# A mixture-of-experts kernel: the second bias gets its own semaphore and a later place in the queue, and one low part a place further ahead on VectorE

## The chip, the cores and the metric

One core of a Trainium2 chip. Its engines are TensorE (PE; PEld is its weight load), VectorE (DVE), ScalarE (ACT), GpSimd (POOL) and SyncE (SP, which here only issues DMAs). The metric is the device time of one execution in microseconds (us), the median over several runs.

## What is computed

A block of a language model: embedding rows are gathered, a causal attention layer and then a mixture-of-experts layer are added. The expert layer, cut to what matters here:

```python
xf = layernorm(h).reshape(N, D)                  # N = 4096 tokens, D = 256
top1 = argmax(softmax(xf @ wg), axis=-1)         # one of E = 8 experts for each token
# rank within the expert; at most 641 rows for each expert (capacity), the rest dropped
eb = buf[:E * capacity].reshape(E, capacity, D)
h1 = gelu(einsum('ecd,edf->ecf', eb, W1) + b1[:, None, :])   # F = 1024
y  = einsum('ecf,efd->ecd', h1, W2) + b2[:, None, :]         # b2: the second bias
out = h + where(valid, y[slot], 0) * combine_weight
```

## The kernel before

The program has two phases. The attention phase works through 16 groups of 256 tokens, routes each token and scatters its row (256 values, its weight, mean, reciprocal deviation and token number; 260 in all) into a table in DRAM, `slots`, ordered by expert. The expert phase then handles the eight experts one after the other.

Every engine has its own instruction stream, written by hand in program order; semaphores tie the streams together (`then_inc` on the instruction that ends, `wait_ge` ahead of the one that needs it). Nothing is reordered on an engine: what stands behind a waiting instruction waits too.

For an expert, the rows are loaded as five tiles of 128 rows (`xs`) and two extra rows (`xe`), and its second bias, spread over 128 partitions, as `b2t`. There are two sets of each, for even and odd experts. Then:

- DVE normalises the tiles (`normalise`, L1311 to L1319; L1318 is the instruction), into `xn`, and the extra rows into `xne`.
- PE turns them (transposes) in three steps (`turn`, L1234 to L1248): tiles 0 and 1, tiles 2 and 3, then tile 4 with the extra rows.
- A matrix product in full precision is made of three passes over a high and a low part. ACT copies each turned pair rounded, as `xh` (`turned`, L1190), and DVE makes the low part `xl` from it (`turned`, L1327 to L1332; L1330).
- The up product (PE, L1278) comes in 16 units: eight of 384 columns (tiles 0 to 2), which need the low parts of the first two turns, then eight of 258 columns. Each unit has six matmuls. ACT makes the gelu of a unit (L1218) and its rounded copy `hh` (L1211), DVE the low part `hl` (L1378). Among the first units' low parts DVE also adds the weighted bias to the rows (`add_bias`, L1321 to L1325): this is the only reader of `b2t`.
- The down product (PE, L1297) takes each tile in 24 matmuls. The extra row is done on DVE (`acc`, L1366 and L1369) and summed by PE in L1290. DVE finishes the tiles (L1350), and POOL scatters them to the output.

For experts 1 to 7 the normalising, the turns and the low parts are made while the expert before is in work. For expert 0 they stand alone at the start of the phase. There SP issues, when the last row has been scattered: three loads of expert 0's tiles (0 and 1, 2 and 3, 4; L1139), its extra rows (L1129), its bias (L1130), then tiles, extra rows and bias of expert 1 (`load_rows`), then the weights of expert 2. Tile 4, the extra rows and the bias count on one semaphore, `d_first[2]`, up to 48, on which the normalisation of tile 4 waits. From expert 1 on the tiles, extra rows and bias count on `d_xs`, and each normalisation waits for all three.

DVE's order for expert 0 (L1337 to L1343): normalise tiles 0 to 3, low part of the first turn, normalise tile 4 and the extra rows, low part of the second turn, of the third turn. PE's: turn 0, turn 1, six stand-in matmuls (`idle_work`, L1253), the first up unit, turn 2 (L1282), the other units.

Of the kernel before, what the change touches and what calls it, by code (L numbers as in the profile page):

```python
# [21 lines left out]
P = 128  # L22
# [39 lines left out]
def wait(engine, semaphore, value):  # L62

    if isinstance(value, int) and value <= 0:
        return
    engine.wait_ge(semaphore, value)
# [985 lines left out]
def expert_phase(nc, sb_in, sem, v):  # L1052
# [12 lines left out]
    TURNS = NX // 2  # L1065
# [11 lines left out]
    with ExitStack() as scope:  # L1077
# [17 lines left out]

        d_xs = [sem(f"d_xs{q}") for q in range(2)]
        d_first = [sem(f"d_first{r}") for r in range(TURNS)]
        d_out = [sem(f"d_out{j}") for j in range(NX)]
        e_turn, e_up, e_down = sem("e_turn"), sem("e_up"), sem("e_down")
        a_xh, a_weh, a_gelu, a_hh = (sem("a_" + n) for n in ("xh", "weh", "gelu", "hh"))  # L1100
# [4 lines left out]
        def row_of(e, j):  # L1105
            return xe[e.slot][:, :] if j == EXTRA else xs[e.slot][:, j, :]

        def expert(n, off):
            if isinstance(n, int) and not 0 <= off < E:
                return None  # L1110
            return Turn(n, off, 2)
# [6 lines left out]
        def sync(sp):  # L1118

            def rows_of(e):  # L1120
                return slots[bass.ds(e.times(SL), ROWS), :]

            def load_rows(e):
                sp.dma_start(xs[e.slot][:, :, :], rows_of(e)[0:NT * P].rearrange("(p j) c -> p j c", j=NT)
                             ).then_inc(d_xs[e.slot], 16)
                load_extra(e, d_xs[e.slot])

            def load_extra(e, done):
                sp.dma_start(xe[e.slot][:, :], rows_of(e)[NT * P:ROWS]).then_inc(done, 16)  # L1129
                sp.dma_start(b2t[e.slot][:, :], b2[bass.ds(e.times(1), 1), :].to_broadcast([P, D])).then_inc(done, 16)  # L1130

            sp.wait_ge(d_rows, 16 * NG)
            for i in range(RING):
                sp.wait_ge(d_slot[i], 16 * GB * NG // RING)
            first = expert(0, 0)
            tiles = rows_of(first)[0:NT * P].rearrange("(p j) c -> p j c", j=NT)
            for r in range(TURNS):
                js = slice(2 * r, min(2 * r + 2, NT))
                sp.dma_start(xs[0][:, js, :], tiles[:, js, :]).then_inc(d_first[r], 16)  # L1139
            load_extra(first, d_first[TURNS - 1])  # L1140
            load_rows(expert(0, 1))

            def step(n, i):
                e, e2 = expert(n, i), expert(n, i + 2)
                if e2:

                    hold(sp, a_weh, e.times(PIECES, PIECES))
                    hold(sp, v_wel, e.times(PIECES, PIECES))
                    for k in range(KC):
                        load_half[0](sp, e2.times(1), e2.slot, k)  # L1150
                    hold(sp, v_acc, e.times(FC, FC))
                    for k in range(KC):
                        load_half[1](sp, e2.times(1), e2.slot, k)
                    for j in range(NX):
                        hold(sp, d_out[j], e.times(16, 16))
                    load_rows(e2)

            steps(sp, step)
            for j in range(NX):
                sp.wait_ge(d_out[j], 16 * E)  # L1160
# [143 lines left out]
        def vector(dve):  # L1304
            def split(e, c):
                q = e.slot
                wait(dve, a_weh, e.times(PIECES, c + 1))
                dve.tensor_tensor(wl[q][:, c * PC:(c + 1) * PC], raw[q][:, c * PC:(c + 1) * PC],  # L1308
                                  wh[q][:, c * PC:(c + 1) * PC].bitcast(F32), ALU.subtract).then_inc(v_wel, 1)

            def normalise(e, j):  # L1311

                row = row_of(e, j)
                if e.off == 0:
                    dve.wait_ge(d_first[j // 2], 48 if j // 2 == TURNS - 1 else 16)
                wait(dve, d_xs[e.slot], e.round(48, 48) if e.slot else e.round(48))
                wait(dve, e_turn, e.times(TURNS))
                dve.tensor_scalar(xne[:, :] if j == EXTRA else xn[:, j, :], row[:, 0:D], row[:, D + 1:D + 2],  # L1318
                                  row[:, D + 2:D + 3], ALU.subtract, ALU.mult).then_inc(v_exn, 1)  # L1319

            def add_bias(e, j):  # L1321

                row = row_of(e, j)
                dve.scalar_tensor_tensor(out=row[:, 0:D], in0=b2t[e.slot][0:row.shape[0], :], scalar=row[:, D:D + 1],
                                         in1=row[:, 0:D], op0=ALU.mult, op1=ALU.add).then_inc(v_b2, 1)  # L1325

            def turned(e, r):  # L1327
                wait(dve, a_xh, e.times(TURNS, r + 1))
                at, to = turn_columns(r)
                dve.tensor_tensor(xl[e.slot][:, :, at:to],  # L1330
                                  turn_bank[r % 2][:, 0:KC * (to - at)].rearrange("p (k t) -> p k t", k=KC),
                                  xh[e.slot][:, :, at:to].bitcast(F32), ALU.subtract).then_inc(v_xl, 1)  # L1332

            e0 = expert(0, 0)
            for c in range(PIECES):
                split(e0, c)
            for j in range(4):  # L1337
                normalise(e0, j)
            turned(e0, 0)
            normalise(e0, 4)  # L1340
            normalise(e0, 5)
            turned(e0, 1)
            turned(e0, 2)  # L1343

            def finish(e, s, j):
                row = row_of(e, j)
                wait(dve, e_down, e.times(NX, s + 1))
                wait(dve, v_b2, e.times(NX, j + 1))
                wait(dve, d_out[j], e.times(16))
                dve.scalar_tensor_tensor(out=ys[j][:, :], in0=down_bank(j)[0:row.shape[0], 0:D],  # L1350
                                         scalar=row[:, D:D + 1], in1=row[:, 0:D],
                                         op0=ALU.mult, op1=ALU.add).then_inc(v_ys, 1)

            def extra_hidden(e):
                wait(dve, v_hl, e.times(NU, NU))
                dve.tensor_tensor(gx[:, :], hh[:, :, NT * P].bitcast(F32), hl[:, :, NT * P].bitcast(F32), ALU.add
                                  ).then_inc(v_gx, 1)

            def extra_products(e, first, last):

                rest = raw[e.slot][:, KC * F:].rearrange("p (c d) -> p c d", c=FC)
                wait(dve, v_gx, e.times(1, 1))
                for c in range(first, last):
                    if c == 0:
                        wait(dve, e_down, e.times(NX, DOWN.index(EXTRA) + 1 - NX))
                        dve.tensor_scalar(acc[:, :], rest[:, 0, :], gx[:, 0:1], None, ALU.mult).then_inc(v_acc, 1)  # L1366
                    else:
                        wait(dve, v_acc, e.times(FC, c))
                        dve.scalar_tensor_tensor(out=acc[:, :], in0=rest[:, c, :], scalar=gx[:, c:c + 1], in1=acc[:, :],  # L1369
                                                 op0=ALU.mult, op1=ALU.add).then_inc(v_acc, 1)  # L1370

            def step(n, i):
                e, e1 = expert(n, i), expert(n, i + 1)
                for u in range(NU):
                    half, f = divmod(u, FC)
                    at, to = HALF[half]
                    wait(dve, a_hh, e.times(NU, u + 1))
                    dve.tensor_tensor(hl[:, f, at:to], gl[u % 4][:, 0:to - at], hh[:, f, at:to].bitcast(F32), ALU.subtract  # L1378
                                      ).then_inc(v_hl, 1)
                    if 2 <= u < 2 + NX:  # L1380
                        add_bias(e, u - 2)
                    if e1 and u >= NU - NX:
                        normalise(e1, u - NU + NX)
                extra_hidden(e)
                pieces = iter(range(PIECES))
                for s, j in enumerate(DOWN):
                    if e1:
                        for _ in range((2, 2, 2, 2, 0, 0)[s]):
                            split(e1, next(pieces))
                    finish(e, s, j)  # L1390
                    if e1 and s < TURNS:
                        turned(e1, s)
                    if s < 3:
                        extra_products(e, (0, 3, 6)[s], (3, 6, 8)[s])

            steps(dve, step)
# [27 lines left out]
```

## Time and profile before

| | us |
|---|---|
| median of three runs | 589.43 |
| the three runs | 586.78, 589.53, 589.43 |
| the profiled execution, its span | 590.8 |
| its attention phase, to the last scattered row's issue | about 320 |
| its expert phase | about 270 |

The profile is of one execution. PE is busy for 93% of its span, DVE for 75%, ACT for 56%. In the timeline a line gives the start, the busy time, the engine and source line, the operation, the tile written and the tiles read; in brackets stands how long the engine was idle ahead of it and what ended that. In the chain of work that ended last each line has a start, a time and what it was spent on. The table of stretches gives the busy time of each engine with its number of instructions, the TensorE clock that was granted (1.00 is 2.4 GHz, 0.50 is 1.2 GHz), the share of the DMA engines' time and the rate.

### The profile page before, as it was taken

What the parts mean: (1) busy time and instruction counts of PE and PEld (TensorE: products, weight loads), DVE (VectorE), ACT (ScalarE), POOL (GpSimd) and SP (SyncE); (2) the same over time, 40 slices, a digit from 0 to 9 for tenths busy, and PEclk for the clock granted to TensorE, in tenths of its full rate; (3) what the DMA queues carried; (4) which work ended last, traced back from release to release, by engine and by line L of the source; (5) the groups of instructions that cost most, each with busy time, mean ns of one, the idle gap of its engine ahead of it and who ended that gap; (6) DMA issues with size and microseconds to landing.
All of it is one profiled execution on the core that took longest, in us unless ns stands there. A gap on an engine that the chain in (4) does not pass through costs nothing.

```text
span 590.8 us, 14237 instructions
## 1 busy us (share of the span) xinstructions
PE 549.1 (93%) x5173; PEld 468.8 (79%) x5179; DVE 444.5 (75%) x1196; ACT 328.8 (56%) x728; POOL 261.3 (44%) x346
## 2 busy tenths in 40 slices
PE   6986989999999999998889899999999999999992
PEld 4765777777877788785554799999999999999991
DVE  7444678889999999988646396968778786959550
ACT  3412566665666666665533483929393838475620
POOL 6635767778767777766553003030303021212111
PEclk9987999999999999999889799999999999999997
DMA  3799766786777687673113303334342415040000
GB/s 110 209 266 286 249 227 216 231 266 230 233 222 235 194 240 225 207 232 106 39 54 99 135 1 110 127 110 128 101 134 89 144 56 176 23 143 16 22 21 13
DMA packets 45109, 87.52 MB, mean 148 GB/s; under 512 B 7219, under 2 KB 34090, under 8 KB 41392
## 3 DMA queue, kind: packets, MB, share of 16 engines
q1 hardware_dynamic: 39024, 73.82, 40.3%
q0 software_dynamic: 5248, 12.66, 6.4%
q8 instruction: 42, 0.69, 0.5%
q10 hardware_dynamic: 768, 0.13, 0.1%
q14 instruction: 27, 0.22, 0.1%
HBM read 53.63 MB, written 31.69 MB: 144 GB/s over the span
## 4 chain that ended last, share of the span: by engine, by line
PE 77%; DMA 6%; DVE 6%; issue 4%; POOL 3%; ACT 1%; SPq 0%; POOLq 0%; ACTq 0%
PE M L688 14%; PE PV L1297 11%; PE S L1278 10%; PE C L1278 10%; PE M L1297 8%; PE PV L832 6%; PE C L724 6%; PE S L740 4%; PE M L630 3%; PE M L709 2%; PE M L1243 2%; DMA qs<-nm 1%; DMA ks<-k_parts 1%; DMA k_parts<-kp 1%; DMA h<-in_L_tok_weight_dram,idt 1%
## 5 line engine op out<-in xcount | busy, mean ns | idle before, releaser
L1170 POOL DMA_INDIRECT out_dram<-ys,xs x40 | 39.7, 994 | 212.0 <-DVE ys L1350 196.0
L535 ACT ACTIVATE pt<-C 128x512 f32<-128x512 f32 x128 | 76.2, 596 | 61.5 <-PE C L724 52.1
L477 POOL TENSOR_SCALAR_AFFINE_SELECT pt<-pt 128x512 f32<-128x512 f32 x128 | 82.0, 645 | 41.2 <-ACT pt L535 39.9
L918 DVE TENSOR_REDUCE mx<-S 128x4 f32<-128x512 f32 x128 | 86.7, 682 | 13.4 <-PE S L740 9.1
L1378 DVE TENSOR_TENSOR hl<-gl,hh 128x258 fp32r<-128x258 f32 (+1 forms) x128 | 62.8, 492 | 36.7 <-ACT hh L1211 33.4
L1218 ACT ACTIVATE gl<-S,biases 128x384 f32<-128x384 f32 (+1 forms) x64 | 34.0, 533 | 55.0 <-PE S L1278 54.0
L832 PE MATMUL PV<-pt,va 128*32 128x128 f32 x1024 | 55.5, 290 | 4.8 <-issue 3.2
L1211 ACT ACTIVATE hh<-gl 128x258 fp32r<-128x258 f32 (+1 forms) x128 | 59.3, 470 | 0.0
L740 PE MATMUL S<-ks,qs 128*128 128x128 bf16 x512 | 50.3, 222 | 5.4 <-DMA ks<-k_parts 3.1
L1297 PE MATMUL PV<-weh,hh 128*128 128x256 f32 x192 | 55.1, 287 | 0.0
L724 PE MATMUL C<-qs,ks 97*128 97x128 bf16 x512 | 51.8, 225 | 2.9 <-DMA qs<-nm 2.2
L1297 PE MATMUL PV<-weh,hl 128*128 128x256 f32 x192 | 54.0, 281 | 0.0
L1297 PE MATMUL PV<-wel,hh 128*128 128x256 f32 x192 | 53.7, 280 | 0.0
L724 PEld LDWEIGHTS C<-qs,ks 97*128 97x128 bf16 x512 | 29.5, 99 | 29.0 <-issue 24.7
L1278 PE MATMUL S<-xh,weh 128*128 128x258 f32 (+1 forms) x128 | 40.5, 317 | 2.0 <-DVE xl L1330 2.0
L1308 DVE TENSOR_TENSOR wel<-w_raw,weh 128x512 fp32r<-128x512 f32 x64 | 40.8, 681 | 0.7 <-ACT weh L1184 0.7
L1278 PE MATMUL C<-xh,weh 128*128 128x258 f32 (+1 forms) x128 | 40.5, 316 | 0.0
L1278 PE MATMUL S<-xh,wel 128*128 128x258 f32 (+1 forms) x128 | 40.3, 315 | 0.0
L688 PE MATMUL M<-xth,wh 128*128 128x256 f32 x128 | 39.3, 307 | 1.1 <-issue 0.8
L1278 PE MATMUL C<-xl,weh 128*128 128x258 f32 (+1 forms) x128 | 40.3, 315 | 0.0
L1278 PE MATMUL C<-xh,wel 128*128 128x258 f32 (+1 forms) x128 | 40.3, 314 | 0.0
L740 PEld LDWEIGHTS S<-ks,qs 128*128 128x128 bf16 x512 | 34.7, 99 | 7.0 <-issue 5.4
(180 smaller groups left out, 1667.2 us busy)
## 6 DMA issues: line engine op xcount, KB each, us to landing
w_raw<-in_L_ffn_W_dram SPq DMA_DIRECT2D x32, 512.0 KB
qs<-q_parts SPq DMA_DIRECT2D x48, 256.0 KB
ks<-k_parts SPq DMA_DIRECT2D x48, 256.0 KB
q_parts<-qp SPq DMA_DIRECT2D x16, 384.0 KB
k_parts<-kp SPq DMA_DIRECT2D x16, 384.0 KB
rows_of_slots<-w_raw SPq DMA_DIRECT2D x6, 877.5 KB, 8.3
xs<-rows_of_slots SPq DMA_DIRECT2D x7, 650.0 KB
out_dram<-h SPq DMA_DIRECT2D x16, 256.0 KB, 6.6
```

The costliest lines, as they stand in the source:

```text
L477: pool.affine_select(out=buf[:, :, :], in_=buf[:, :, :], compare_op=ALU.is_ge, fill=0.0, base=0, pattern=[[0, 4], [1, S]], channel_multipl ...
L535: act.activation(pt[u % 4][:, :, :], bC[u % 2][:, :].rearrange("p (j t) -> p j t", j=4), ACT.Exp, scale=SCALE).then_inc(a_exp, 1)
L688: last = pe.matmul(dst, lhs[a](k), rhs[b](k), start=(m == 0), stop=(m == len(pairs) - 1))
L724: last = pe.matmul(bC[u % 2][:, j * S:(j + 1) * S], ks[g.slot][0:KS_ROWS + 1, hh, b * S:(b + 1) * S], qs[g.slot][0:KS_ROWS + 1, hh, b * S: ...
L740: last = pe.matmul(dst[:, j * S:(j + 1) * S], qs[g.slot][:, hh, b * S:(b + 1) * S], ks[g.slot][:, hh, b * S:(b + 1) * S], start=True, stop ...
L832: last = pe.matmul(bPV[32 * j:32 * j + 32, (u % QUADS) * S:(u % QUADS + 1) * S], va[g.slot][:, b, hh, :], pt[u % 4][:, j, :], start=True, ...
L918: dve.tensor_reduce(mx[g.slot][:, 4 * (u % QUADS):4 * (u % QUADS) + 4, u // QUADS], bS[u % 2][:, :].rearrange("p (j t) -> p j t", j=4), AX ...
L1211: act.activation(hh[:, f, at:to], gl[u % 4][:, 0:to - at], ACT.Copy).then_inc(a_hh, 1)
L1278: last = pe.matmul(up_bank[u % 4][:, 0:to - at], w1[a][:, k, f * P:(f + 1) * P], xt[b][:, k, at:to], start=(m == 0), stop=(m == len(terms) ...
L1297: last = pe.matmul(bank[:, 0:D], ht[b][:, c, j * P:(j + 1) * P], w2[a][:, c, :], start=(m == 0), stop=(m == len(terms) - 1))
L1308: dve.tensor_tensor(wl[q][:, c * PC:(c + 1) * PC], raw[q][:, c * PC:(c + 1) * PC], wh[q][:, c * PC:(c + 1) * PC].bitcast(F32), ALU.subtrac ...
L1378: dve.tensor_tensor(hl[:, f, at:to], gl[u % 4][:, 0:to - at], hh[:, f, at:to].bitcast(F32), ALU.subtract).then_inc(v_hl, 1)
```

## The change

The second bias no longer counts on the semaphore of the rows. It has one of its own for each set, `d_b2`, on which `add_bias` waits; the normalisations wait for tiles and extra rows alone. For expert 0 its load is issued behind the three loads of expert 1; for experts 2 to 7 it stays where it was. On DVE the low part of the second turn (tiles 2 and 3) is put ahead of the normalisations of tile 4 and the extra rows.

```diff
+        d_b2 = [sem(f"d_b2{q}") for q in range(2)]
...
                 load_extra(e, d_xs[e.slot])
+                load_b2(e)
 
             def load_extra(e, done):
                 sp.dma_start(xe[e.slot][:, :], rows_of(e)[NT * P:ROWS]).then_inc(done, 16)
-                sp.dma_start(b2t[e.slot][:, :], b2[bass.ds(e.times(1), 1), :].to_broadcast([P, D])).then_inc(done, 16)
+
+            def load_b2(e):
+                sp.dma_start(b2t[e.slot][:, :], b2[bass.ds(e.times(1), 1), :].to_broadcast([P, D])
+                             ).then_inc(d_b2[e.slot], 16)
...
             load_extra(first, d_first[TURNS - 1])
             load_rows(expert(0, 1))
+            load_b2(first)
...
                 if e.off == 0:
-                    dve.wait_ge(d_first[j // 2], 48 if j // 2 == TURNS - 1 else 16)
-                wait(dve, d_xs[e.slot], e.round(48, 48) if e.slot else e.round(48))
+                    dve.wait_ge(d_first[j // 2], 32 if j // 2 == TURNS - 1 else 16)
+                wait(dve, d_xs[e.slot], e.round(32, 32) if e.slot else e.round(32))
...
             def add_bias(e, j):
 
                 row = row_of(e, j)
+                wait(dve, d_b2[e.slot], e.round(16, 16))
                 dve.scalar_tensor_tensor(out=row[:, 0:D], in0=b2t[e.slot][0:row.shape[0], :], scalar=row[:, D:D + 1],
...
             turned(e0, 0)
+            turned(e0, 1)
             normalise(e0, 4)
             normalise(e0, 5)
-            turned(e0, 1)
             turned(e0, 2)
```

## Rows read from the trace of the kernel before

**Rows 1.** The page's first line.
```profile
span 590.8 us, 14237 instructions
```

**Rows 2.** The chain that ended last, at the start of the expert phase.
```profile
323.37 5.19 DMA b2t<-in_L_ffn_b_dram
```

**Rows 3.** Timeline of all engines, 316 to 350 us: expert 0's start.
```profile
324.56 0.34 SPq L1130 DMA_DIRECT2D b2t<-in_L_ffn_b_dram  x1
...
326.74 0.60 ACT L1190 ACTIVATE xh<-M 128x512 fp32r<-128x512 f32 x1 [0.37 <-PE M L1243]
...
326.76 1.24 PE L1253 MATMUL PV<-constb,trib 128*128 128x512 bf16 x5
328.58 0.41 DVE L1318 TENSOR_SCALAR xne<-xs 128x256 f32<-128x256 f32 x1 [1.49 <-DMA b2t<-in_L_ffn_b_dram]
328.91 0.39 DVE L1318 TENSOR_SCALAR xne_extra<-xe 2x256 f32<-2x256 f32 x1
329.23 0.67 DVE L1330 TENSOR_TENSOR xl<-M,xh 128x512 fp32r<-128x512 f32 x1
...
329.96 0.44 PE L1278 MATMUL S<-xh,weh 128*128 128x384 f32 x1 [1.96 <-DVE xl L1330]
...
332.54 0.39 ACT L1190 ACTIVATE xh<-M 128x260 fp32r<-128x260 f32 x1 [5.20 <-PE M L1246]
...
334.24 1.10 ACT L1218 ACTIVATE gl<-S,biases 128x384 f32<-128x384 f32 x2
...
339.78 0.48 DVE L1324 SCALAR_TENSOR_TENSOR xs<-b2t,xs 128x256 f32<-128x256 f32 x1
```

**Rows 4.** Busy time and granted clock by stretch.
```profile
324.00:328.00 4.00, 2.94 (x15) 1.39 (x14) 2.17 (x5) 1.20 (x2) 0.00 (x0) 1.00 0.67 198
330.50:338.00 7.50, 7.50 (x27) 6.81 (x26) 1.28 (x3) 4.17 (x7) 0.00 (x0) 0.54 0.17 69
331.00:337.50 6.50, 6.50 (x22) 5.81 (x21) 0.99 (x2) 4.00 (x7) 0.00 (x0) 0.50 0.12 49
279.50:283.00 3.50, 3.50 (x37) 2.38 (x38) 3.29 (x13) 0.97 (x2) 1.84 (x3) 0.53 0.10 38
333.00:340.00 7.00, 7.00 (x29) 7.00 (x28) 2.20 (x5) 5.39 (x10) 0.00 (x0) 0.66 0.00 0
```

**Rows 5.** Timeline of PE in the attention phase: one earlier pause.
```profile
279.49 0.18 PE L809 MATMUL M<-oh,trib 128*128 128x8 bf16 x1 [1.03 <-DVE oh L1016]
```

**Rows 6.** Timelines of PE and ACT: a turn, and the up stage of expert 1.
```profile
357.45 0.27 PE L1243 MATMUL M<-identf,xne 128*128 128x128 f32 x1
...
358.21 0.38 PE L1297 MATMUL M<-weh,hh 128*128 128x256 f32 x1
...
358.32 0.39 ACT L1190 ACTIVATE xh<-M 128x260 fp32r<-128x260 f32 x1 [1.87 <-PE M L1246]
...
364.69 0.34 PE L1278 MATMUL S<-xh,weh 128*128 128x384 f32 x1
...
368.04 0.58 ACT L1218 ACTIVATE gl<-C,biases 128x384 f32<-128x384 f32 x1
...
378.92 0.28 PE L1297 MATMUL PV<-weh,hh 128*128 128x256 f32 x1
...
379.12 0.48 ACT L1218 ACTIVATE gl<-C,biases 128x258 f32<-128x258 f32 x1
```

**Rows 7.** Timelines of DVE, PE and ACT: expert 0 from its last units on.
```profile
346.32 0.43 DVE L1378 TENSOR_TENSOR hl<-gl,hh 128x258 fp32r<-128x258 f32 x1 [0.24 <-ACT hh L1211]
...
346.66 0.41 DVE L1318 TENSOR_SCALAR xne<-xs 128x256 f32<-128x256 f32 x1
...
348.07 0.28 PE L1297 MATMUL PV<-weh,hh 128*128 128x256 f32 x1
...
348.27 0.48 ACT L1218 ACTIVATE gl<-C,biases 128x258 f32<-128x258 f32 x1
...
359.64 1.01 DVE L1369 SCALAR_TENSOR_TENSOR acc<-w_raw,gx,acc 128x256 f32<-128x256 f32 x2
...
361.23 0.59 PE L1290 MATMUL C<-acc,ones 128*2 128x256 f32 x2
```

**Rows 8.** Loads of rows (tile xs): issue to landing.
```profile
DMA to landing us min/median/max: 2.3/2.4/3.2
```

## The prediction

> **What bounds the kernel now.** I read the page first for the span: one profiled execution took 590.8 us [rows 1], 1.4 us more than the median of the runs (589.43) and 1.3 us more than the slowest of them (589.53). The edit only touches the moment at which the expert phase starts, so the next view was the chain of work that ended last, from 300 us on. Up to 323.37 us it runs over the attention phase, the last scattered rows and SP's issues; then it stands for 5.19 us on one transfer, expert 0's second bias b2t [rows 2]. From there on it is PE without a break to the end of the phase. So what PE starts with at 329.96 us is on the path, and what PE loses later in its own stream is too.
>
> Then the timeline around that point [rows 3]. PE's stand-in matmuls (L1253) start at 326.76 and run 1.24 us, to 328.00; then PE stands idle for 1.96 us until the first up matmul at 329.96, released by the second low part on DVE (L1330, 329.23 + 0.67 = 329.90). That low part had its operand early: ACT's rounded copy ran from 326.74 for 0.60 us, to 327.34. It was late because it is queued on DVE behind the normalisation of tile 4 (L1318, 328.58), before which DVE had stood idle for 1.49 us, since 327.09, for b2t, which nobody reads before 339.78 (L1324).
>
> The third view is busy time and granted clock by stretch [rows 4]. From 324 to 328 the clock was 1.00 although PE was busy for only 2.94 of 4.00 us. After the pause PE ran at full clock for less than a microsecond, and from 331.0 to 337.5 it was fully busy at 0.50, the 1.2 GHz level, with a mean of 0.54 from 330.5 to 338.0. That half-clock time is 7.5 x (1 - 0.54) x 2 = 6.9 us. PE ran into the same thing once before: after an idle time of 1.03 us at 279.49 the mean clock from 279.5 to 283.0 was 0.53 [rows 4, 5].
>
> **The change, part by part.** *The wait and the order on DVE.* Both edits move the same instruction. After them the second low part follows the first one and waits for ACT alone: 327.34, plus a hand-over of at most the 0.06 us seen between L1330 and PE (329.90 to 329.96), plus 0.67, ends at 328.07; PE can start at 328.13. The stand-in matmuls end at 328.00, so they don't hold it. Gain: 329.96 - 328.13 = **1.83 us**.
>
> The normalisations of tile 4 and of the two extra rows now start at 328.0 instead of 328.58 and take 0.72 us together (0.41 + 0.39, of which some 0.08 overlap). They end at about 328.8. Who waits for that is the third turn of PE, which is queued behind the first six up matmuls and so comes at 328.13 + 1.05 = 329.18, with 1.05 from six of expert 1's matmuls (0.175 us apart, rows 6 give 14.23 us for the whole stage). Cover: 0.4 us. They need tile 4's rows and the extra rows, which were issued ahead of 323.37; a load of rows took 2.3 to 3.2 us from issue to landing [rows 8], so 326.6 at the latest. Cost nothing; without that cover each microsecond would cost one.
>
> *The bias moved on SP's queue.* Its one DMA issue passes the three of expert 1 (rows, extra rows, bias), which go out some 0.4 us earlier and are read only from 346.66 on; the weights for expert 2 behind it keep their place. The landing of the bias in its new place isn't shown. Bounds: 5.19 us after an issue at about 324.6, so 329.8, and the end of all transfers, after which the DMA share is 0.00 from 333 us on [rows 4]. Its reader, add_bias, comes at 339.78 before, and about 3.9 us earlier after (below): 335.9. Both ends are hidden; nothing in the sum. If it came later than that, DVE's next low part of the hidden rows would queue behind it.
>
> *The added wait* stands in front of each of 48 add_bias instructions. Its price isn't shown; the nearest rows are expert 1's normalisation, which waits on two semaphores and yet starts 0.34 us after a low part of 0.43 us, so 0.09 us before that one's end (346.32 and 346.66 [rows 7]). A wait that is already met costs 0.00 there, and less than nothing is excluded since nothing is taken away; I take 0.
>
> *The clock.* Forecast: with PE's pause gone, the clock stays at 2.4 GHz. What it gives back is read from expert 1, which does the same 96 up matmuls at full clock: 364.69 to 378.92, 14.23 us [rows 6]. Expert 0 also has the third turn among them; at full clock the same turn takes from 357.45 to the next matmul at 358.21, 0.76 us [rows 6]. Together 14.99 us, against 329.96 to 348.07 = 18.11 us before [rows 3, 7]. Gain: **3.12 us**; lower bound 0 (it falls all the same). The Trainium skill (TensorE: Matmul & The Clock Gate, Terms) prices throttled time at its length times one minus the clock's share. That would be 3.45 us for the half-clock time above, and 0.3 us more in the sum; where rows of the same work at both levels stand, I go by those.
>
> *What is late next.* ACT has then less time to keep up. Its first gelu is behind the third turn: transposes at 329.18, the rounded copy 0.87 us after (357.45 to 358.32 [rows 6]), at 330.05, and the gelu 1.70 us after that because of the table load (332.54 to 334.24 [rows 3]), at 331.75. The third gelu follows 1.54 us later (two gelus and a rounded copy: 334.24 + 1.10 + 0.44), and from third to sixteenth ACT needs 11.08 us back to back (368.04 to 379.12 [rows 6]): 344.37, against 348.27 before [rows 7], 3.90 us earlier. PE gains 1.83 + 3.12 = 4.95 up to the down matmuls. So ACT, and DVE behind it, lie 1.05 us further behind PE. PE's own up matmuls don't meet this (its last waits for the twelfth gelu, which ends some 0.4 us ahead). The extra row does: DVE, without idle time from there, ends its products at 359.64 + 1.01 = 360.65 before, and PE's L1290 takes them at 361.23 [rows 7], a slack of 0.58 us. PE then waits there 1.05 - 0.58 = **0.47 us**; bounds 0 (DVE catches up) and 1.05 (no slack in fact). I take 0.47, as every link has a row. Afterwards DVE has idle time and later experts keep their distance.
>
> Sum: 1.83 + 3.12 - 0.47 = 4.48 us. The profiled execution would go from 590.8 to 586.3, the median from 589.43 to **584.9 us**, -0.76%.
>
> **The rivals.** *A, the clock falls all the same.* For it: a pause of 1.03 us at 279.49 went with a fall, and from 324.4 to 326.8 PE does only two short turns with pauses between. Against it: with those the clock stood at 1.00 until after the long pause. The price is all of the clock's term, and no lag arises: 589.43 - 1.83 = 587.6. The Trainium skill (TensorE: Matmul & The Clock Gate, Part 4) says that transposes do not count as PE work in the same way for the clock; by it the turns at 325 would be idle time that stays, and A would come out. The trace doesn't bear that out for this stretch, where the clock stood.
>
> *B, a shorter fall.* The stretch at 279.5 was 3.5 x 0.47 x 2 = 3.3 us at half clock, about half of the one at 331. Half of the clock's term and no lag: 589.43 - 1.83 - 1.56 = 586.0.
>
> *C, slower: the third turn becomes PE's wait.* If the rows of tile 4 land late, now that expert 1's rows follow them closer, PE stands in its queue behind the first six up matmuls, and the clock falls from that pause. From a landing at 328.5 on each microsecond costs one; with the clock's term lost the gain is gone when they land at 330.3, and 0.5% is lost at 333.3. In the profile all transfers had ended by 333. Priced at that: 589.43 + 2.9 = 592.3. Against it: those rows go out ahead of what was moved.
>
> *D, the wait goes elsewhere at once* (ACT's copy or PE's second turn is later than the records say), so that half of the first gain is lost and the clock stays unclear: 588.5, no difference.
>
> **How the numbers follow.** Forecast 0.62, A 0.18, B 0.10, C 0.03, D 0.07. The forecast's own range is its lag's bounds, 584.4 to 585.4, and what the runs differ by from one to the next, 1.4 us to a side of their middle: 583.2 to 586.8. To leave out no more than 2 in 10 the range takes in A: **583.2 to 587.9**. A difference of 0.5% (2.9 us) is about what a measurement of this kernel can tell from no change. Faster by more: the forecast, less the case that the median of before happens to be an execution without the fall (586.78 among its runs is 2.7 below the others, close to the clock's term; the time after would be about the same), and half of B: 0.62. Within 0.5%: A, D, the rest: 0.33. Slower: 0.05, C and what I don't see.
>
> **What would show each step.** The second L1330 at 327.4 right after the first; the first up matmul at 328.1 with an idle time of about 0.1 ahead of it; granted clock 1.00 from 328 to 345; the first down matmul some 15.0 us after the first up matmul; a wait of about 0.5 us of PE's L1290 for acc; add_bias of expert 0 with no wait for b2t. The prediction is wrong if the clock is 0.50 again behind 328 us, if PE waits at the third turn, or if PE's up matmuls wait for gelus.

## The result, and the profile after

| | before | after |
|---|---|---|
| median, us (six runs each) | 589.48 | 585.95 |
| lowest and highest, us | 586.78, 591.93 | 583.89, 586.82 |
| profiled execution, span, us | 590.8 | 582.5 |

The ratio of after to before is 0.9922, with a 95% interval of 0.9893 to 0.9952; in a second series of runs (e5 below) it was 0.9892, 0.9865 to 0.9919. By these two ratios the change gains 0.8 to 1.1%, 4.6 to 6.4 us. All ratios are of fast executions; in the series of e1 to e4 the five of 31 of the kernel before that took over 1.5% longer than its fastest are left out.

The two spans differ by 8.3 us, which is more than the change made. Both programs are the same up to SP's first issue of expert 0's tiles (L1139 before, L1144 after), and that issue came at 321.65 us before and at 318.35 after: 3.3 us of the difference were there before the first changed instruction. From here on I therefore count from that issue, which I call the anchor. To the end of the span it is 269.2 us before and 264.2 after: 5.0 us.

The timeline of the changed kernel, all engines, at the start of the expert phase (line numbers are its own; L1284 is the up matmul, L1324 the normalisation, L1337 the low part):

```profile
318.35 1.29 SPq L1144 DMA_DIRECT2D xs<-rows_of_slots  x3
...
320.77 0.82 SPq L1134 DMA_DIRECT2D b2t<-in_L_ffn_b_dram  x2
321.06 1.38 DVE L1324 TENSOR_SCALAR xne<-xs 128x256 f32<-128x256 f32 x4 [3.10 <-DMA xs<-rows_of_slots]
...
321.86 1.30 PE L1249 MATMUL M<-identf,xne 128*128 128x128 f32 x8 [1.07 <-DVE xne L1324]
322.55 1.25 ACT L1196 ACTIVATE xh<-M 128x512 fp32r<-128x512 f32 x2 [5.88 <-PE M L1249]
323.00 1.46 PE L1259 MATMUL PV<-constb,trib 128*128 128x512 bf16 x6
323.18 1.34 DVE L1337 TENSOR_TENSOR xl<-M,xh 128x512 fp32r<-128x512 f32 x2 [0.73 <-ACT xh L1196]
324.43 0.40 DVE L1324 TENSOR_SCALAR xne<-xs 128x256 f32<-128x256 f32 x1
324.57 0.44 PE L1284 MATMUL S<-xh,weh 128*128 128x384 f32 x1
324.76 0.40 DVE L1324 TENSOR_SCALAR xne_extra<-xe 2x256 f32<-2x256 f32 x1
```

The two low parts now stand back to back (323.18, x2), the normalisations of tile 4 and the extra rows behind them wait for nothing, and the first up matmul starts at 324.57, 0.11 us after the stand-in matmuls have ended (323.00 + 1.46), with no wait recorded ahead of it. From the anchor that is 6.22 us, against 329.96 - 321.65 = 8.31 before [rows 3].

Its busy time and granted clock by stretch, and its chain that ended last there:

```profile
321.80:325.00 3.20, 3.03 (x16) 1.83 (x17) 2.47 (x6) 1.20 (x2) 0.00 (x0) 1.00 0.79 234
325.00:336.00 11.00, 11.00 (x69) 10.62 (x68) 6.05 (x14) 9.33 (x20) 0.00 (x0) 1.00 0.32 109
```

```profile
318.35 2.69 DMA xs<-rows_of_slots
...
321.06 0.75 DVE xne L1324 x2
...
321.86 0.67 PE M L1249 x4
...
322.55 0.61 ACT xh L1196
...
323.18 1.35 DVE xl L1337 x2
...
324.57 1.32 PE S L1284 x6
```

The clock is 1.00 where it was 0.50 before [rows 4], and the transfer of the bias is gone from the chain: what stands in its place are the rows' own landing, two normalisations, one turn, one rounded copy and the two low parts. The rows on which the lag was reckoned:

```profile
329.65 0.58 ACT L1224 ACTIVATE gl<-C,biases 128x384 f32<-128x384 f32 x1
...
330.53 0.59 ACT L1224 ACTIVATE gl<-C,biases 128x384 f32<-128x384 f32 x1
...
331.40 0.59 ACT L1224 ACTIVATE gl<-S,biases 128x384 f32<-128x384 f32 x1
...
339.80 0.28 PE L1303 MATMUL PV<-weh,hh 128*128 128x256 f32 x1
...
340.00 0.48 ACT L1224 ACTIVATE gl<-C,biases 128x258 f32<-128x258 f32 x1
...
351.37 0.99 DVE L1376 SCALAR_TENSOR_TENSOR acc<-w_raw,gx,acc 128x256 f32<-128x256 f32 x2
...
352.94 0.59 PE L1296 MATMUL C<-acc,ones 128*2 128x256 f32 x2
```

And two gelus of expert 1 in the profile of before, behind the one at 368.04 [rows 6]:

```profile
369.10 0.58 ACT L1218 ACTIVATE gl<-C,biases 128x384 f32<-128x384 f32 x1
...
370.15 0.58 ACT L1218 ACTIVATE gl<-S,biases 128x384 f32<-128x384 f32 x1
```

The first down matmul of expert 0 with the change comes at 339.80, 21.45 us from the anchor against 26.42 before, and 15.23 us after the first up matmul against 18.11. ACT's last gelu stands 0.20 us behind it, as before (348.27 and 348.07 [rows 7]), and the extra row's products end at 352.36, 0.58 us ahead of PE's L1296, as before (L1290).

### The profile page after: what moved, and what is told of

Read it like the earlier page. It is cut to its first block, busy times and chain, and to the rows that moved or that the text cites. A ratio compares the mean times of both kernels' runs of the same rounds, so it can differ in the third digit from the quotient of the medians.

```text
span 582.5 us, 14243 instructions
## 1 busy us (share of the span) xinstructions
PE 540.4 (93%) x5179; PEld 461.4 (79%) x5179; DVE 448.6 (77%) x1196; ACT 328.6 (56%) x728; POOL 260.0 (45%) x346
## 4 chain that ended last, share of the span: by engine, by line
PE 73%; DVE 11%; DMA 7%; issue 4%; POOL 3%; ACT 1%; POOLq 0%; SPq 0%; ACTq 0%
PE PV L1303 12%; PE M L688 12%; PE S L1284 10%; PE C L1284 10%; PE M L1303 8%; PE PV L832 5%; PE C L724 5%; PE S L740 3%; PE M L630 3%; DVE mx L918 2%; DMA qs<-nm 2%; PE M L1249 2%; DMA ks<-k_parts 2%; PE M L709 1%; DMA k_parts<-kp 1%
## 5 line engine op out<-in xcount | busy, mean ns | idle before, releaser
L1284 PE MATMUL S<-xh,weh 128*128 128x258 f32 (+1 forms) x128 | 40.2, 314 | 0.1
L1284 PE MATMUL C<-xh,weh 128*128 128x258 f32 (+1 forms) x128 | 39.9, 311 | 0.0
L1284 PE MATMUL S<-xh,wel 128*128 128x258 f32 (+1 forms) x128 | 39.8, 311 | 0.0
L1284 PE MATMUL S<-xl,weh 128*128 128x258 f32 (+1 forms) x128 | 39.8, 311 | 0.0
L1284 PE MATMUL C<-xl,weh 128*128 128x258 f32 (+1 forms) x128 | 39.8, 311 | 0.0
L1284 PE MATMUL C<-xh,wel 128*128 128x258 f32 (+1 forms) x128 | 39.7, 310 | 0.0
```

The costliest lines, as they stand in the source:

```text
L1284: last = pe.matmul(up_bank[u % 4][:, 0:to - at], w1[a][:, k, f * P:(f + 1) * P], xt[b][:, k, at:to], start=(m == 0), stop=(m == len(terms) ...
```

## The experiments

All profiles that follow are of single executions. In the table "first up" and "first down" are the first up and the first down matmul of expert 0 and "to the end" is the end of the span, all counted from the anchor; "stage" is from the first up matmul to the first down matmul; "clock behind" is the granted clock over the first microseconds of the up matmuls.

| kernel | first up | stage | first down | to the end | clock behind |
|---|---|---|---|---|---|
| before | 8.31 | 18.11 | 26.42 | 269.2 | 0.50 |
| the change | 6.22 | 15.23 | 21.45 | 264.2 | 1.00 |
| the change again (e5, e11) | 6.28, 6.22 | 15.23, 15.23 | 21.50, 21.44 | 264.2, 264.2 | 1.00, 1.00 |
| order only (e1) | 6.30 | 15.82 | 22.12 | 264.8 | 1.00 |
| semaphore and place only (e2, e9, e10) | 6.74, 6.94, 6.88 | 15.23 (all) | 21.97, 22.17, 22.10 | 264.7, 264.9, 264.8 | 1.00 (all) |
| before, pause filled (e3) | 8.39 | 15.25 | 23.64 | 266.4 | 1.00 |
| the change, not filled (e4, e8) | 6.28, 6.19 | 15.23, 18.14 | 21.50, 24.33 | 264.2, 267.1 | 1.00, 0.50 |
| bias at its old place (e6) | 6.30 | 15.23 | 21.53 | 264.2 | 1.00 |
| low part last (e7) | 5.48 | 15.49 | 20.96 | 263.7 | 1.00 |

**e1, the order alone.** The kernel before with

```diff
             turned(e0, 0)
+            turned(e0, 1)
             normalise(e0, 4)
             normalise(e0, 5)
-            turned(e0, 1)
             turned(e0, 2)
```

> The change's order on VectorE alone: the bias stays on the rows' semaphore and in its old place in the queue. Theory (the start is set by the second low part, and the pause ahead of it makes the clock fall): the first up matmul comes 6.2 to 6.5 us after SP's issue of the first tiles, as with the whole change (6.22 us in its profile, 8.31 before), the third turn on PE waits 0.1 to 0.6 us for the bias's landing, the clock stays at 1.00 from there to the down stage, and the time is 3.5 to 4.9 us under before (ratio 0.992 to 0.994). Rival (the wait for the bias is what costs, wherever it stands): PE now waits at the third turn instead, the clock falls from that pause, and the time is within 1.5 us of before.

The ratio is 0.9926 (0.9887 to 0.9965). From its timeline (lines of the kernel before):

```profile
324.10 0.44 PE L1278 MATMUL S<-xh,weh 128*128 128x384 f32 x1
...
325.01 0.41 DVE L1318 TENSOR_SCALAR xne<-xs 128x256 f32<-128x256 f32 x1 [0.97 <-DMA b2t<-in_L_ffn_b_dram]
...
325.34 0.40 DVE L1318 TENSOR_SCALAR xne_extra<-xe 2x256 f32<-2x256 f32 x1
325.79 0.33 PE L1243 MATMUL M<-identf,xne 128*128 128x128 f32 x1 [0.38 <-DVE xne_extra L1318]
```

The wait for the bias is still there (0.97 us on DVE), but it now stands ahead of the third turn, where PE waits 0.38 us for it instead of 1.96 (the stage is 0.59 us longer than with the change), and the clock does not fall. The rival did not come. In these traces, moving one line gives 4.3 of the 5.0 us (264.8 against 269.2 to the end).

**e2, e9, e10, the semaphore and the place alone.** The changed kernel with VectorE's old order (the edit of e1 taken back).

> The bias's own semaphore and later place alone, VectorE's order as before. Theory: tile 4 and the extra rows land in time, their normalisations take 0.72 us in front of the second low part, so the first up matmul comes 6.7 to 7.0 us after SP's issue of the first tiles; PE's pause is 0.4 to 0.7 us and the clock stays at 1.00; gain 1.4 + 3.1 = 4.5 us (ratio 0.992). Rival (only the order helps, as tile 4 itself lands late): the first up matmul at 8 us or later, clock 0.50 for some microseconds behind it, within 0.5 us of before.

```profile
323.82 0.40 DVE L1324 TENSOR_SCALAR xne<-xs 128x256 f32<-128x256 f32 x1
324.14 0.39 DVE L1324 TENSOR_SCALAR xne_extra<-xe 2x256 f32<-2x256 f32 x1
324.46 0.67 DVE L1337 TENSOR_TENSOR xl<-M,xh 128x512 fp32r<-128x512 f32 x1
325.19 0.44 PE L1284 MATMUL S<-xh,weh 128*128 128x384 f32 x1 [0.70 <-DVE xl L1337]
```

The start is where it was expected: tile 4 has landed, and two normalisations of 0.64 us cost PE a pause of 0.70 us. But the ratio was 0.9952 (0.9924 to 0.9979), a smaller gain than the 4.5 us of the trace, and the mean granted clock of its twelve executions was 0.973, like that of before. Two more executions were profiled.

> A second profiled execution of the kernel with the bias's own semaphore alone. Its timed executions had the mean clock of before (0.973), though its first profile shows no fall at the start of the experts. Theory (PE's pause of some 0.5 us there, with the short turns ahead, lets the clock fall in some executions): 0.50 for 3.4 or 6.9 us behind the first up matmuls here or in the next, the stage then 16.5 to 18.1 us instead of 15.2. Rival (chance of where the falls of the attention phase lie): clock 1.00 behind the start in both, stage 15.2 us.

> A third profiled execution of the kernel with the bias's own semaphore alone, for the same question: theory, clock 0.50 behind the first up matmuls in one of the three, stage 16.5 to 18.1 us; rival, 1.00 in all three and the half-clock time in the attention phase, stage 15.2 us.

Neither has a fall behind the start, in line with the rival: the half-clock time of the third lies in the attention phase. What the timing lacks against the trace isn't settled by these; e1 and e2 have overlapping intervals.

**e3, the pause filled in the kernel before.**

```diff
-            idle_work(6)
+            idle_work(14)
```

> The kernel before, with 14 stand-in matmuls instead of 6 where PE stood idle for 1.96 us: PE has no pause there, but the first up matmul starts no earlier. Theory (the pause makes the clock fall): first up matmul 8.3 us after SP's issue of the first tiles as before, clock 1.00 from there to the down stage, first down matmul 15.0 to 15.3 us after the first up matmul instead of 18.1; the time 2.6 to 3.1 us under before in those executions of before that have the fall (ratio about 0.995). Rival A (the clock falls whatever PE does there, for instance because of the turns): the clock is 0.50 behind the first up matmuls all the same, 18 us, ratio 1.00.

```profile
325.33 3.19 PE L1253 MATMUL PV<-constb,trib 128*128 128x512 bf16 x14
...
327.73 0.41 DVE L1318 TENSOR_SCALAR xne<-xs 128x256 f32<-128x256 f32 x1 [1.55 <-DMA b2t<-in_L_ffn_b_dram]
...
329.11 0.45 PE L1278 MATMUL S<-xh,weh 128*128 128x384 f32 x1 [0.59 <-DVE xl L1330]
```

```profile
329.00:336.00 7.00, 6.89 (x38) 6.50 (x39) 1.60 (x4) 4.82 (x10) 0.00 (x0) 1.00 0.26 107
```

The first up matmul is as late as before (8.39 us), the pause ahead of it is 0.59 us instead of 1.96, the clock stays at 1.00, and the stage takes 15.25 us instead of 18.11. The ratio is 0.9954 (0.9925 to 0.9984). That prices the clock's term by itself, at 18.11 - 15.25 = 2.86 us. Rival A, that the clock falls whatever PE does there, did not come. This is one execution; how often the clock falls with and without the pause is counted below, behind e8.

**e4 and e8, the pause put into the changed kernel.** Here the six stand-in matmuls are taken out.

```diff
-            idle_work(6)
+            idle_work(0)
```

> The changed kernel with the six stand-in matmuls taken out: the first up matmul starts no later, but PE stands idle for some 1.4 us between the second turn and it, with only two short turns in the 2.8 us before. Theory (a pause makes the clock fall): the clock falls behind it, to 0.50 for 3.4 to 6.9 us, and 1.5 to 3.1 us of the gain go: 587.5 to 589 us. Rival (the clock's term is not set by PE's pauses here): clock 1.00, the time as with the change, 585 to 586 us.

In its profile the clock did not fall, against the theory; the ratio, 0.9971 (0.9945 to 0.9998), said that something was lost all the same, and the mean clock of its executions was 0.974 against 0.977 and 0.978 of the changed kernel's two series. So a second execution was profiled.

> A second profiled execution of the changed kernel without stand-in matmuls: its timed executions have a lower mean clock than those without the pause (about 0.973 against 0.978), though the clock didn't fall there in its profile. Theory (behind a pause of 1.4 us it falls in some executions): 0.50 for 3.4 or 6.9 us behind the first up matmuls in this one, or not; the chance is about half. Rival (its lost clock lies elsewhere): clock 1.00 there, more half-clock time in the attention phase.

The timeline of PE in the first execution, then in the second:

```profile
319.56 1.39 PE L1249 MATMUL M<-identf,xne 128*128 128x128 f32 x8 [0.70 <-DVE xne L1324]
322.36 0.44 PE L1284 MATMUL S<-xh,weh 128*128 128x384 f32 x1 [1.41 <-DVE xl L1337]
322.63 0.33 PE L1284 MATMUL S<-xl,weh 128*128 128x384 f32 x1
322.81 0.34 PE L1284 MATMUL S<-xh,wel 128*128 128x384 f32 x1
```

```profile
323.02 1.31 PE L1249 MATMUL M<-identf,xne 128*128 128x128 f32 x8 [0.64 <-DVE xne L1324]
325.74 0.44 PE L1284 MATMUL S<-xh,weh 128*128 128x384 f32 x1 [1.41 <-DVE xl L1337]
326.02 0.48 PE L1284 MATMUL S<-xl,weh 128*128 128x384 f32 x1
326.30 0.52 PE L1284 MATMUL S<-xh,wel 128*128 128x384 f32 x1
```

And their clocks by stretch, in the same order:

```profile
322.00:329.00 7.00, 6.64 (x37) 6.26 (x38) 2.46 (x6) 4.59 (x9) 0.00 (x0) 1.00 0.48 180
```

```profile
326.00:333.00 7.00, 7.00 (x24) 6.31 (x24) 1.31 (x4) 3.22 (x6) 0.00 (x0) 0.51 0.50 169
```

One program, the same pause of 1.41 us ahead of the first up matmul in both, and in one execution the clock stands while in the other it goes to 0.50, so that the third matmul comes 0.28 us after the second instead of 0.18. The stage goes from 15.23 to 18.14 us. So a pause of this length does not make the clock fall each time. Over all thirteen profiled executions, PE stands idle for 1.41 us or more ahead of the first up matmul in three (before, e4, e8), and the clock falls behind it in two of them; in the other ten, where it stands idle for 0.70 us or less, it falls in none. In all thirteen two short turns stand ahead of the pause, so what a pause does without them isn't shown. The stand-in matmuls are worth keeping with the change.

**e5 and e11, the change itself again.**

> The changed kernel itself, once more, beside the next three on one chip. Theory: first up matmul 6.2 to 6.3 us after SP's issue of the first tiles, clock 1.00 from there to the down stage in its profile, stage of 15.2 us; mean clock of its executions some 0.004 above that of before (the fall behind the pause is gone where before had it), ratio 0.991 to 0.994. Rival (the clock's falls only moved): mean clock as before's, ratio 0.996 to 0.998.

> A third profiled execution of the changed kernel: theory, as in the first two no fall behind the first up matmuls, stage 15.2 us, first up matmul 6.2 to 6.3 us after SP's issue of the first tiles, 264.2 us from that issue to the end. Rival (its pauses of 1.1 us and less ahead of the turns let the clock fall too, in some executions): 0.50 within 10 us of the issue.

At the first up and the first down matmul three profiled executions of the changed kernel agree to 0.06 us from the anchor on. The ratio of e5, 0.9892, lies below the 0.991 to 0.994 that were expected; the kernel before was slower in that series (median 591.24 us). What differs between the profiles is what lies ahead of the anchor. The cores view of e5, then of e11:

```profile
core 0: 580.5 us, clock 0.984
```

```profile
core 0: 585.7 us, clock 0.972
```

Their anchors lie at 316.2 and 321.5 us: 5.3 us of difference, which is all of the difference of the spans (5.2), from one program. Up to the anchor the granted clock was 0.98 in e5 and 0.96 in e11, so more of the attention phase ran at half clock in e11. That is not all of it: in e4 the clock was 0.97 up to the anchor, which came at 316.1 us all the same. What else moves the anchor stays open.

**e6, the bias at its old place.** The changed kernel with `load_b2(first)` ahead of `load_rows(expert(0, 1))`.

> The changed kernel, but expert 0's bias is issued at its old place, ahead of expert 1's loads; it keeps its own semaphore and VectorE its new order. Theory (the place in the queue does nothing): first up matmul 6.2 to 6.5 us after SP's issue of the first tiles, no wait at the third turn, stage 15.2 us. Rival (the transfer of the bias slows the tiles that land beside it): first up matmul 0.3 us or more later than with the change, or PE waits at the third turn.

The first up matmul comes at 6.30 us, the first down matmul at 21.53, within 0.08 us of the change: the later place in the queue does nothing that can be seen.

**e7, the next thing on the path.** The changed kernel, with the first unit's low part passes last:

```diff
-            idle_work(6)
+            idle_work(3)
...
-                    wait(pe, v_xl, e.times(TURNS, TURNS - 1 + half))
+                    start = isinstance(n, int) and i == 0 and u == 0
+                    if start:
+                        wait(pe, a_xh, TURNS - 1)
+                    else:
+                        wait(pe, v_xl, e.times(TURNS, TURNS - 1 + half))
...
+                    if start:
+                        terms.sort(key=lambda t: t[2])
                     for m, (k, a, b) in enumerate(terms):
+                        if start and m == 2 * KC:
+                            wait(pe, v_xl, TURNS - 1)
```

> The changed kernel, and the first up unit of expert 0 takes its four passes without the low part xl first, so it waits for ACT's rounded copy alone and for the second low part only ahead of its last two matmuls; three stand-in matmuls instead of six, so that PE is free by then. Theory (the second low part sets the start): first up matmul 5.6 us after SP's issue of the first tiles instead of 6.2, first down matmul 0.5 to 0.6 us earlier from there; of the time 0.1%, which the timing can't tell from the change. Rival (VectorE's rows of tile 4 are next): PE waits at the third turn for them and the first down matmul is under 0.3 us earlier.

```profile
323.50 0.44 PE L1292 MATMUL S<-xh,weh 128*128 128x384 f32 x1
...
324.41 0.39 DVE L1332 TENSOR_SCALAR xne_extra<-xe 2x256 f32<-2x256 f32 x1
324.86 0.33 PE L1249 MATMUL M<-identf,xne 128*128 128x128 f32 x1
```

The start is 0.74 us earlier than with the change and the first down matmul 0.49; the other 0.26 is given back at the third turn, which now follows the extra rows' normalisation by 0.06 us (324.41 + 0.39). Both theories have a part. On the same chip its ratio is 0.9905 (0.9881 to 0.9929) and that of the change 0.9892: the timing can't tell them apart, the trace puts it 0.5 us ahead.

## Why the prediction was right, and where it was not

The time, 585.95 us, lies in the range and within 1.1 us of the forecast of 584.9; the direction and the cause held. By its steps:

- *The start.* Forecast 1.83 us, measured 8.31 - 6.22 = 2.09 (2.03 to 2.09 in three profiles). The mechanism is shown by e1 and e2: either edit takes away most of it alone, since with either the second low part no longer stands behind the wait for the bias. The two do not add up: at the first down matmul e1 is 0.7 us behind the change, e2 0.5 to 0.7. The 0.26 us that the forecast lacked are not the edits' work. It started from the end of ACT's second rounded copy in the profile of before, 327.34, which is 5.69 us from the anchor; there DVE had waited 0.23 us for tiles 2 and 3 to land (at 325.26). With the change that copy ended 5.45 us from the anchor, and in e3, which has the loads of the kernel before, 5.40.
- *The third turn.* Forecast at nothing, with a cover of 0.4 us: no wait of PE in the profile after. e1 shows the cost where the cover is gone: 0.38 us of wait and 0.59 us of the stage.
- *The clock.* Forecast 3.12 us, measured 18.11 - 15.23 = 2.88, and 2.86 in e3, which only adds stand-in matmuls. The stage at full clock is 15.23 us instead of the 14.99 of the forecast; most of that stands at two places, where the second of two up matmuls comes 0.28 us after the first (324.57 and 324.85; 326.48 and 326.76, behind the third turn), while expert 1's come every 0.175. In e8 the time at half clock is 7.0 x 0.49 x 2 = 6.9 us, and the stages of e4 and e8 differ by 2.91. By the product of the Trainium skill (TensorE: Matmul & The Clock Gate, Terms), throttled time times one minus the clock's share, the estimate for e8 would be 3.4 us; stages of the same work came nearer.
- *What is late next.* This term was wrong: 0.47 us forecast, 0.00 measured. The step that failed is "from third to sixteenth ACT needs 11.08 us back to back". In expert 1 ACT was not back to back; its gelus of 384 columns stood 1.05 us apart because PE's units did (six matmuls, 0.175 us each). Where ACT had work waiting, with the change from 329.65 on, they are 0.88 us apart (329.65, 330.53, 331.40). From third to sixteenth it took 10.35 us (329.65 to 340.00) instead of 11.08, so ACT caught up, and its last gelu stood 0.20 us behind the first down matmul, as before. No wait of PE for the extra row exists.
- *The added wait.* Forecast at nothing. From the first down matmul to the end it is 242.7 us before, with the change, and in e1, which has no added wait.
- *The bias.* Its reader comes at 332.03, 13.7 us from the anchor and 11 us after its issue, with no wait; e6 shows that its place is of no account.
- *The sum.* 4.48 us forecast, 4.97 measured at the first down matmul and 5.0 at the end: the start 0.26 too small, the clock 0.24 too large, the lag 0.47 too large.
- *The rivals.* A and B did not come: ten profiles here (the change three times, e1, e2, e3, e6, e7, e9, e10) run the two turns with pauses of about 0.6 to 1.1 us ahead of the first and show the clock at 1.00 behind. A's row, the 1.03 us pause that went with a fall [rows 4, 5], was no measure for this place. It was not the only such fall either: in the profile of before the clock is also at 0.50 from 293.3 to 300.1 us, behind idle times of PE of 0.97 and 0.71 us. So short pauses can go with a fall elsewhere in this kernel; what decides isn't shown. The Trainium skill says (TensorE: Matmul & The Clock Gate, Part 4) that transposes do not count as PE work in the same way for the clock, from which the prediction drew that A would come out. These ten profiles don't show whether the turns count, as none has the pause without turns. C and D did not come: the rows of tile 4 were there.
- *Medians.* They differ by 3.53 us in the first series and by 7.82 in the second (591.24 and 583.42), the stretch from the anchor by 5.0. That the median fell within 1.1 us of the forecast is therefore in part luck. The anchor's place alone can make such differences: it moves by 5.3 us between executions of the changed kernel. And before need not have the fall in each execution, as e4 and e8 show for a somewhat shorter pause. The forecast also took what it read from one execution off the median of others. A timed execution is 1.7 us longer than its span (584.24 and 582.5), so the profiled execution of before took about 592.5 us by this estimate, more than any of the six timed ones (at most 591.93).

## What to carry to other kernels

When an engine's idle time ends with a transfer, ask which instruction behind the wait is the one that matters: moving it ahead of the wait was worth as much as taking the wait away. A pause of PE can have two prices, its own length and what the clock takes afterwards; here the second was the larger one (2.9 of 5.0 us), and filling the pause with matmuls that nobody reads gave it back in e3, where the late start itself stayed. An engine's spacing in a stage that another engine paces is no measure of what it needs when it is behind.

## What the runs showed that I had not expected

- The same program with the same pause of 1.41 us lost its clock in one execution and not in another (e8, e4).
- A gelu and a rounded copy of 384 columns, 0.58 and 0.52 us by themselves, follow each other every 0.88 us on ACT where there is work waiting: consecutive ones overlap by some 0.1 us each.
- Before the first changed instruction the same instructions took from 316.2 to 321.5 us. Two spans of single executions can therefore differ by as much as the whole gain of this change; counted from an event that both kernels share, the first down matmul repeats within 0.06 us in three executions of the change and within 0.2 us in e2, e9 and e10.
